# Four chained graph layers: the attention's target logits made from a gathered x2 row per edge instead of a per-node table

## The chip, the cores and the metric

The kernel runs on 1 core of one Trainium2 chip. The metric is the device time of one execution in microseconds, median of several runs. Everything is float32 unless said otherwise.

## What is computed

Four graph layers over 50,000 nodes with 128 features, and 25,000 edges (src, dst) with dst sorted. Each layer is pre-normed and residual:

```python
h = jnp.maximum(_layernorm(x), 0.0); x = x + L0(h, edges, edge_type)     # sums of messages, then a GRU cell
h = jnp.maximum(_layernorm(x), 0.0); x = x + L1(h, edges)                # relu((h + agg + mean) @ W)
h = jnp.maximum(_layernorm(x), 0.0); x = x + L2(h, edges)                # graph attention
h = jnp.maximum(_layernorm(x), 0.0); x = x + L3(h, edges)                # two SAGE convolutions
```

The change concerns the end of L1 and the start of L2, whose core is:

```python
xt = (x @ W.T + bias).reshape(n, H, C)               # H = 4 heads of C = 32
alpha_src = jnp.sum(xt * a_src, axis=-1)             # [n, 4]
alpha_dst = jnp.sum(xt * a_dst, axis=-1)             # [n, 4]
alpha = jax.nn.leaky_relu(alpha_src[row] + alpha_dst[col], 0.2)
# softmax of alpha over the edges of each target, messages xt[row] * alpha, summed per target
```

Here `x` is the normed h of the layer. alpha_src and alpha_dst are linear in h, so each is h times a 128x4 matrix plus a constant.

## The kernel before, in words

The nodes are 98 groups (GROUPS) of 512, each a [128, 4x128] tile in SBUF (W = 512 columns, 256 KB in memory). The edges are 196 columns (COLS) of 128, in 49 steps (STEPS) of four. The program is a chain of stages, each a block with an instruction stream per engine written out by hand, kept apart by semaphores inside and by a barrier at the end. Stages in order: first_edges, gru_nodes, edge_sums e1, gin_nodes, gat_rows, gat_weights, gat_sums, spread_nodes gn, edge_sums e3, spread_nodes s1, edge_sums e4, spread_nodes s2. All tables between stages (x1, q1, x2, ...) lie in device memory; the sums of edges stay in SBUF (`sums`).

gin_nodes (L1039 on) is the node side of layer 2: x2 = x1 + relu(q1 + spread sums + bias). Per group q: GpSimd copies four windows of `sums` into gin_win (L1108); TensorE multiplies them by w1 into gin_pW (L1230); ScalarE copies that to gin_zr (L1176); VectorE makes the 0/1 matrix gin_hot from the place table (L1118); TensorE writes the bias (L1237) and adds hot x zr (L1241) in gin_pB; VectorE adds q1 (L1125), then relu and x1 (L1128). SP loads x1 and q1 four groups ahead and stores x2. Beyond that, each group is normed here for the next layer: statistics and aggregates on VectorE (L1134, L1140), deviation on ScalarE (L1183), reciprocal and shift on VectorE (L1148, L1150), four normalising activations into gin_hn (L1191), four transposes into gin_pC (L1251), a copy to gin_hT (L1200), four products with w_ad into gin_pD (L1260), a copy to gin_ad (L1206), and a store of 8 KB into the table `ad` (L1085). The order on TensorE in the loop is window(q+1), turn_new(q-3), spread(q), targets(q-4):

```python
            for q in range(Q + 5):
                if q + 1 < Q:
                    window(q + 1)
                if 0 <= q - 3 < Q:
                    turn_new(q - 3)
                if q < Q:
                    spread(q)
                if 0 <= q - 4 < Q:
                    targets(q - 4)
```

gat_rows (L1274 on) is the edge side of the attention. GpSimd issues, for each of 196 columns, a gather of 128 source rows of x2 (512 bytes each, L1301) and a gather of 128 target rows of `ad` (16 bytes each, L1304). The source rows are normed and transposed once more and multiplied by w_cat (128x132: xt and alpha_src), with the bias of xt_bias, into gat_pX (L1383 to L1393); ScalarE keeps the result in `sums` (L1364). gat_weights then adds alpha_src and alpha_dst per head (L1465), applies the leaky relu (L1466) and forms the softmax over sorted segments.

Of the kernel before, what the change touches and what calls it, by code (L numbers as in the profile page):

```python
# [1035 lines left out]
def gin_nodes(nc, A, K):  # L1036

    S = K["sem"]
    with ExitStack() as st:  # L1039
        c = Ctx(nc, st)  # L1040
        IN, QN, WIDE = 11, 8, 4 * W
        x = c.sb("gin_x", [P, IN, W]); q1 = c.sb("gin_q1", [P, QN, W]); lr = c.sb("gin_place", [P, 2, WIDE], U8)
        win = c.sb("gin_win", [P, 2, W]); zr = c.sb("gin_zr", [P, 2, W]); pl = c.sb("gin_hot", [P, 2, W])
        hn = c.sb("gin_hn", [P, 2, W]); hT = c.sb("gin_hT", [P, 2, W]); ad = c.sb("gin_ad", [P, 3, GROUP * HEADS])
        bs = c.sb("gin_bn", [P, 2, GROUP, 6]); mv = c.sb("gin_mv", [P, 2, GROUP, 2]); sd = c.sb("gin_sd", [P, 2, GROUP])
        rs = c.sb("gin_rs", [P, 2, GROUP]); nm = c.sb("gin_nm", [P, 2, GROUP])
# [4 lines left out]
        pC = [c.ps(f"gin_pC{b}", [P, W]) for b in range(2)]; pD = c.ps("gin_pD", [P, 2, GROUP * HEADS]); pV = c.ps("gin_pV", [SPLIT, D])  # L1051
        Z = K["sums"]
        sx, sq, sl, so, sa = (S[m] for m in ("node_x_in", "pair_in", "place_in", "node_x_out", "gin_ad_out"))
# [4 lines left out]
        def _(sp):  # L1058
            def load(q):
                if q >= IN:  # L1060
                    sp.wait_ge(S["gin_hn"], q - IN + 1)
                    sp.wait_ge(so[(N0 + q - IN) % 3], 16 * ((N0 + q - IN) // 3 + 1))
# [20 lines left out]
            def store_ad(q):  # L1083
                sp.wait_ge(S["gin_ad"], q + 1)
                sp.dma_start(rows(K["ad"], q), ad[:, q % 3, :]).then_inc(sa[q % 3], 16)  # L1085

            for q in range(-4, Q + 6):
                if 0 <= q + 4 < Q:
                    if (q + 4) % 4 == 0:
                        load_places((q + 4) // 4)  # L1090
                    load(q + 4)
                if 0 <= q - 3 < Q:
                    store(q - 3)
                if 0 <= q - 6 < Q:
                    store_ad(q - 6)
            for k in range(3):
                sp.wait_ge(so[k], 16 * ((N0 + Q - 1 - k) // 3 + 1))
                sp.wait_ge(sa[k], 16 * ((Q - 1 - k) // 3 + 1))
# [13 lines left out]
        def _(v):  # L1112
# [17 lines left out]
            def stats(q):  # L1130
                b = q % 2
                v.wait_ge(S["node_xo"], N0 + q + 1)
                for j in range(GROUP):
                    ins = v.bn_stats(bs[:, b, j, :], tile(x[:, q % IN, :], j))  # L1134
                ins.then_inc(S["node_bn"], 1)
                v.wait_ge(S["node_bn"], N0 + q + 1)
                if q >= 2:
                    v.wait_ge(S["node_nm"], q - 1)
                for j in range(GROUP):
                    ins = v.bn_aggr(mv[:, b, j, :], bs[:, b, j, :])  # L1140
                ins.then_inc(S["node_mv"], 1)

            def scale(q):
                b = q % 2
                v.wait_ge(S["node_sd"], q + 1)
                if q >= 2:
                    v.wait_ge(S["gin_hn"], q - 1)
                v.reciprocal(rs[:, b, :], sd[:, b, :]).then_inc(S["node_rs"], 1)  # L1148
                v.wait_ge(S["node_rs"], q + 1)
                v.scalar_tensor_tensor(nm[:, b, :], mv[:, b, :, 0], -1.0, rs[:, b, :], ALU.mult, ALU.mult).then_inc(S["node_nm"], 1)  # L1150

# [8 lines left out]
            for q in range(Q + 2):  # L1160
                if q + 1 < Q:
                    places(q + 1)
                if 0 <= q - 2 < Q:
                    scale(q - 2)
                if 0 <= q - 1 < Q:
                    result(q - 1)
                    stats(q - 1)

        @block.scalar
        def _(act):  # L1170
            def window(q):
# [6 lines left out]
            def deviation(q):  # L1178
                b = q % 2
                act.wait_ge(S["node_mv"], N0 + q + 1)  # L1180
                if q >= 2:
                    act.wait_ge(S["node_rs"], q - 1)
                act.activation(sd[:, b, :], mv[:, b, :, 1], ACT.Sqrt, bias=K["eps"][:, 0:1]).then_inc(S["node_sd"], 1)  # L1183

            def normed(q):
                b = q % 2
                act.wait_ge(S["node_nm"], q + 1)
                if q >= 2:
                    act.wait_ge(S["gin_h_turned"], q - 1)
                for j in range(GROUP):  # L1190
                    ins = act.activation(tile(hn[:, b, :], j), tile(x[:, q % IN, :], j), ACT.Relu, bias=nm[:, b, j:j + 1],  # L1191
                                         scale=rs[:, b, j:j + 1])
                ins.then_inc(S["gin_hn"], 1)

            def turned(q):
                b = q % 2
                act.wait_ge(S["gin_h_turned"], q + 1)
                if q >= 2:
                    act.wait_ge(S["gin_ad_product"], q - 1)
                act.activation(hT[:, b, :], pC[b][:], ACT.Identity).then_inc(S["gin_hT"], 1)  # L1200

            def targets(q):
                act.wait_ge(S["gin_ad_product"], q + 1)
                if q >= 3:
                    act.wait_ge(sa[q % 3], 16 * (q // 3))
                act.copy(ad[:, q % 3, :], pD[:, q % 2, :]).then_inc(S["gin_ad"], 1)  # L1206

            for q in range(Q + 5):
                if q < Q:
                    window(q)  # L1210
# [734 lines left out]
```

## Time and profile before

| | |
|---|---|
| median of 3 runs | 3625.29 us (3623.47 to 3626.78) |
| the profiled execution's own time | 3623.55 us |
| its span, first to last instruction | 3621.7 us |
| mean granted TensorE clock | 0.877 |
| busy over the span | TensorE 2804 us, VectorE 2313, ScalarE 1935, GpSimd 2358 |
| gin_nodes | 1338 to 1718 us |
| gat_rows | 1718 to 2241 us |
| gat_weights | 2241 to 2313 us |

The busy figures are averages over twelve stages with different limits. A change is read in its own stage: which engine is never idle there, and what the others wait for. Times below count from the start of the span. PEld is the loading of weights on TensorE, which overlaps the matmuls; a float32 product of one 128x128 tile shows as two loads and two matmuls.

### The profile page before, as it was taken

The numbers are of one execution on the slowest core, as the hardware profiler recorded it, in microseconds if no ns is written. First come the engines' busy times: TensorE is split into PE (matmuls) and PEld (weight loads), VectorE is DVE, ScalarE is ACT, GpSimd is POOL, SyncE is SP. The second block draws the span as 40 slices with busy tenths as digits, with TensorE's granted clock in tenths as the row PEclk, the third lists the DMA queues.
The fourth block names the chain that finished last, engine by engine and source line by source line (L and its number), as shares of the span: only waits on it lengthen the run. The fifth ranks groups of instructions, "written<-read, shape, count | busy, mean of one in ns | idle before, by whom it ended". The sixth has DMA issues, their size and how long they took to land. (4 is left out here: it accounts for less than half of the span.)

```text
span 3621.7 us, 69005 instructions
## 1 busy us (share of the span) xinstructions
PE 2804.0 (77%) x17690; PEld 2229.9 (62%) x17690; DVE 2313.4 (64%) x8426; ACT 1934.9 (53%) x4321; POOL 2357.6 (65%) x3396
## 2 busy tenths in 40 slices
PE   6887999999967779998344443366556779989999
PEld 4664665666637768888232332255446769967799
DVE  7776777777754449997111112889995665556655
ACT  9994666666645548887222222128883326632233
POOL 6774888989977753442777774134447765577655
PEclk9998999999979989999555555569998999989999
DMA  2222444444438777775111110008887879999999
GB/s 70 63 55 81 155 151 152 155 151 153 152 106 262 247 231 242 239 239 163 26 26 27 27 27 20 0 1 304 317 297 236 253 234 317 320 330 347 326 320 321
DMA packets 414681, 646.77 MB, mean 179 GB/s; under 512 B 77941, under 2 KB 132034, under 8 KB 414290
## 3 DMA queue, kind: packets, MB, share of 16 engines
q1 hardware_dynamic: 376658, 577.66, 47.4%
q0 software_dynamic: 37632, 64.70, 7.1%
q8 instruction: 148, 2.42, 0.3%
q14 instruction: 243, 1.99, 0.2%
HBM read 358.62 MB, written 257.80 MB: 170 GB/s over the span
## 5 line engine op out<-in xcount | busy, mean ns | idle before, releaser
L854 POOL DMA_INDIRECT e_rows<-h,src_row x392 | 399.8, 1020 | 119.3 <-issue 115.3
L1677 POOL COPY s_win<-sums 128x128 f32 x784 | 197.3, 295 | 172.8 <-PE s_pW L1781 151.1
L1315 DVE BATCH_NORM_STATS2 gat_bn<-gat_rows_in 128x6 f32<-128x128 f32 x196 | 42.8, 281 | 414.2 <-DMA gat_rows_in<-x,src_row 414.2
L932 ACT ACTIVATE e_side_T<-e_pT 128x512 f32<-128x512 f32 x196 | 107.1, 595 | 361.1 <-PE e_pT L981 361.0
L887 DVE TENSOR_TENSOR sums<-sums,e_pS 128x128 f32 x588 | 169.7, 289 | 196.8 <-PE e_pS L973 116.0
L1108 POOL COPY gin_win<-sums 128x128 f32 x392 | 140.2, 399 | 224.9 <-PE gin_pW L1230 212.1
L1383 PE MATMUL gat_pT<-ident,gat_h 128*128 128x128 f32 x196 | 54.6, 434 | 298.2 <-ACT gat_h L1350 298.2
L973 PE MATMUL e_pS<-e_hot,e_rows 128*128 128x128 f32 x1176 | 172.4, 292 | 130.0 <-DMA e_rows<-h,src_row 99.8
L1301 POOL DMA_INDIRECT gat_rows_in<-x,src_row x196 | 195.3, 996 | 85.7 <-issue 59.4
L172 POOL DMA_INDIRECT e_rows<-in_x,src_row x196 | 199.5, 1018 | 72.0 <-issue 58.8
L973 PEld LDWEIGHTS e_pS<-e_hot,e_rows 128*128 128x128 f32 x1176 | 148.9, 198 | 152.0 <-DMA e_rows<-h,src_row 116.1
L854 POOL DMA_INDIRECT e_rows<-g,src_row x196 | 196.1, 1000 | 59.7 <-issue 56.9
L1304 POOL DMA_INDIRECT ad_edge<-ad,dst_row x196 | 195.2, 996 | 59.7 <-issue 59.7
L1383 PEld LDWEIGHTS gat_pT<-ident,gat_h 128*128 128x128 f32 x196 | 35.1, 217 | 307.6 <-ACT gat_h L1350 307.6
L1736 ACT ACTIVATE s_zr<-s_pW 128x512 f32<-128x512 f32 x196 | 117.1, 597 | 200.6 <-PE s_pW L1781 200.6
L1677 POOL COPY gn_win<-sums 128x128 f32 x392 | 122.6, 353 | 147.6 <-PE gn_pW L1779 137.9
L1791 PE MATMUL s_pB<-s_zr,s_hot 128*128 128x128 f32 x1568 | 207.9, 276 | 0.0
L1342 ACT ACTIVATE gat_sd<-gat_mv,eps 128x4 f32<-128x4 f32 x49 | 14.6, 298 | 353.2 <-DVE gat_mv L1319 353.2
L1791 PE MATMUL gn_pB<-gn_zr,gn_hot 128*128 128x128 f32 x784 | 116.0, 292 | 109.1 <-ACT gn_zr L1736 108.2
L1791 PEld LDWEIGHTS s_pB<-s_zr,s_hot 128*128 128x128 f32 x1568 | 191.7, 193 | 0.2 <-issue 0.2
L1687 DVE TENSOR_SCALAR s_hot<-s_place,row_no 128x512 f32<-128x512 uint8 x196 | 95.5, 488 | 146.7 <-PE s_pB L1791 131.1
L1791 PEld LDWEIGHTS gn_pB<-gn_zr,gn_hot 128*128 128x128 f32 x784 | 97.3, 195 | 132.2 <-ACT gn_zr L1736 132.2
(325 smaller groups left out, 9255.0 us busy)
## 6 DMA issues: line engine op xcount, KB each, us to landing
e_side_rows<-h SPq DMA_DIRECT2D x196, 256.0 KB, 4.4
gru_x<-in_x SPq DMA_DIRECT2D x98, 256.0 KB, 2.8
gru_win<-sums SPq DMA_DIRECT2D x392, 64.0 KB, 1.9
x<-gru_x SPq DMA_DIRECT2D x98, 256.0 KB, 2.2
h<-gru_h SPq DMA_DIRECT2D x98, 256.0 KB, 2.0
q<-e_side_out SPq DMA_DIRECT2D x98, 256.0 KB
gin_x<-x SPq DMA_DIRECT2D x98, 256.0 KB, 3.6
gin_q<-q SPq DMA_DIRECT2D x98, 256.0 KB, 4.8
```

The source lines that it names most:

```text
L172: pool.indirect_dma_start(g[:, k * GROUP + j, :], None, A["x"], bass.IndirectOffsetOnAxis(K["src_row"][:, i:i + 1], 0), bounds_check=NODES ...
L854: pool.indirect_dma_start(g[:, k * GROUP + j, :], None, table, bass.IndirectOffsetOnAxis(K["src_row"][:, i:i + 1], 0), bounds_check=NODES_ ...
L887: v.tensor_tensor(z, z, tile(pS[s % 2], j), ALU.add).then_inc(S["added"], 1)
L932: act.activation(sT[:, q % 2, :], pT[q % 2][:], ACT.Identity).then_inc(sT_s, 1)
L973: ins = pe.matmul(tile(pS[b], j), g[:, k * GROUP + j, :], tile(oh[:, b, :], j), start=True, stop=True)
L1108: ins = pool.tensor_copy(tile(win[:, q % 2, :], j), Z[:, bass.ds(at[j], P)])
L1301: pool.indirect_dma_start(g[:, k * GROUP + j, :], None, K["x2"], bass.IndirectOffsetOnAxis(K["src_row"][:, i:i + 1], 0), bounds_check=NODE ...
L1304: pool.indirect_dma_start(K["ad_edge"][:, i, :], None, K["ad"], bass.IndirectOffsetOnAxis(K["dst_row"][:, i:i + 1], 0), bounds_check=NODES ...
L1677: ins = pool.tensor_copy(tile(win[:, q % 2, :], j), Z[:, bass.ds(at[j], P)])
L1687: v.tensor_scalar(pl[:, q % 2, :], lr[:, m % 2, r * W:(r + 1) * W], K["row_no"][:, 0:1], None, ALU.is_equal).then_inc(hot_s, 1)
L1736: act.activation(zr[:, b, :], pW[b][:], ACT.Identity).then_inc(zr_s, 1)
L1791: ins = pe.matmul(tile(pB[b], j), tile(pl[:, b, :], j), tile(zr[:, b, :], j), start=True, stop=True)
```

## The change

It takes the norm, the transposes, the product with w_ad and the table `ad` out of gin_nodes, so that this stage only makes x2. In gat_rows the target gather fetches 512-byte rows of x2 as well; source and target tiles lie side by side (eight per step, BOTH), are normed and transposed together, and the target part is a third matmul into columns 128 to 131 of the same gat_pX, with four more columns of weights per edge tile. gat_weights then finds the sum already made. In gin_nodes SP loads five groups ahead instead of four and stores two behind instead of three. The spread stage gn takes over the semaphores of the norm from their start.

```diff
@@ gin_nodes
-        IN, QN, WIDE = 11, 8, 4 * W
+        IN, QN, WIDE = 12, 8, 4 * W
...
-            for q in range(-4, Q + 6):
-                if 0 <= q + 4 < Q:
-                    if (q + 4) % 4 == 0:
-                        load_places((q + 4) // 4)
-                    load(q + 4)
-                if 0 <= q - 3 < Q:
-                    store(q - 3)
-                if 0 <= q - 6 < Q:
-                    store_ad(q - 6)
+            for q in range(-5, Q + 3):
+                if 0 <= q + 5 < Q:
+                    if (q + 5) % 4 == 0:
+                        load_places((q + 5) // 4)
+                    load(q + 5)
+                if 0 <= q - 2 < Q:
+                    store(q - 2)
...
-            for q in range(Q + 2):
+            for q in range(Q + 1):
                 if q + 1 < Q:
                     places(q + 1)
-                if 0 <= q - 2 < Q:
-                    scale(q - 2)
-                if 0 <= q - 1 < Q:
+                if q >= 1:
                     result(q - 1)
-                    stats(q - 1)
...
-            for q in range(Q + 5):
+            for q in range(Q):
                 if q + 1 < Q:
                     window(q + 1)
-                if 0 <= q - 3 < Q:
-                    turn_new(q - 3)
-                if q < Q:
-                    spread(q)
-                if 0 <= q - 4 < Q:
-                    targets(q - 4)
+                spread(q)
@@ gat_rows
-                pool.indirect_dma_start(g[:, k * GROUP + j, :], None, K["x2"],
-                                        bass.IndirectOffsetOnAxis(K["src_row"][:, i:i + 1], 0),
-                                        bounds_check=NODES_PAD - 1, oob_is_err=False).then_inc(S["gathered"][k], 16)
-                pool.indirect_dma_start(K["ad_edge"][:, i, :], None, K["ad"],
-                                        bass.IndirectOffsetOnAxis(K["dst_row"][:, i:i + 1], 0),
-                                        bounds_check=NODES_PAD - 1, oob_is_err=False).then_inc(S["gat_targets"], 16)
-            pool.wait_ge(S["gat_targets"], 16 * COLS)
+                for m, row in enumerate((K["src_row"], K["dst_row"])):
+                    pool.indirect_dma_start(g[:, k * BOTH + m * GROUP + j, :], None, K["x2"],
+                                            bass.IndirectOffsetOnAxis(row[:, i:i + 1], 0),
+                                            bounds_check=NODES_PAD - 1, oob_is_err=False).then_inc(S["gathered"][k], 16)
...
-                for j in range(GROUP):
-                    ins = v.bn_stats(bs[:, b, j, :], g[:, k * GROUP + j, :])
+                for j in range(BOTH):
+                    ins = v.bn_stats(bs[:, b, j, :], g[:, k * BOTH + j, :])
...
-                act.activation(hT[:, s % 2, :], pT[s % 2][:], ACT.Identity).then_inc(S["gat_hT"], 1)
+                for m in range(2):
+                    ins = act.activation(hT[:, s % 2, m * W:(m + 1) * W], pT[s % 2][m][:], ACT.Identity)
+                ins.then_inc(S["gat_hT"], 1)
...
-                    pe.matmul(o, tile(hT[:, s % 2, :], j), K["w_cat"][:], start=True, stop=False)
-                    ins = pe.matmul(o, K["one3"][:], K["xt_bias"][:], start=False, stop=True)
+                    pe.matmul(o, tile(hT[:, s % 2, :], j), K["w_cat"][:], start=True, stop=False, skip_group_check=True)
+                    pe.matmul(o, K["one3"][:], K["xt_bias"][:], start=False, stop=False, skip_group_check=True)
+                    ins = pe.matmul(o[:, D:XT_W], tile(hT[:, s % 2, :], GROUP + j), K["w_ad"][:], start=False, stop=True,
+                                    skip_group_check=True)
@@ gat_weights
-            a_src = G[:, :, D:XT_W].rearrange("p (q c) h -> p h c q", c=2)
-            a_dst = K["ad_edge"][:].rearrange("p (q c) h -> p h c q", c=2)
+            both = G[:, :, D:XT_W].rearrange("p (q c) h -> p h c q", c=2)
             for h in range(H):
-                step(v.tensor_tensor(al[:, h, :, :], a_src[:, h, :, :], a_dst[:, h, :, :], ALU.add))
-            v.scalar_tensor_tensor(al[:], al[:], 0.2, al[:], ALU.mult, ALU.max).then_inc(S["gw_alpha"], 1)
+                ins = v.scalar_tensor_tensor(al[:, h, :, :], both[:, h, :, :], 0.2, both[:, h, :, :], ALU.mult, ALU.max)
+            ins.then_inc(S["gw_alpha"], 1)
```

Two places show the new order. On VectorE in gin_nodes, in the middle of the stage, one group before reads as follows (q is the tile of q1, hot and place those of the 0/1 matrix; the words in brackets are the semaphores waited for):

```order
L1118 TENSOR_SCALAR gin_hot<-gin_place,row_no 128x512 [waits node_spread,place_in0]
L1148 RECIPROCAL gin_rs<-gin_sd 128x4 [waits gin_hn,node_sd]
L1150 SCALAR_TENSOR_TENSOR gin_nm<-gin_mv,gin_rs 128x4 [waits node_rs]
L1125 TENSOR_TENSOR gin_q<-gin_q,gin_pB 128x512 [waits pair_in2,node_spread]
L1128 SCALAR_TENSOR_TENSOR gin_x<-gin_q,gin_x 128x512 [waits node_x_in0,gin_sum]
L1134 BN_STATS gin_bn<-gin_x 128x6 [waits node_xo]
L1134 BN_STATS gin_bn<-gin_x 128x6 x3
L1140 BN_AGGR gin_mv<-gin_bn 128x2 [waits node_nm,node_bn]
L1140 BN_AGGR gin_mv<-gin_bn 128x2 x3
```

and now, two groups of it:

```order
L1107 TENSOR_SCALAR gin_hot<-gin_place,row_no 128x512 [waits node_spread,place_in0]
L1114 TENSOR_TENSOR gin_q<-gin_q,gin_pB 128x512 [waits pair_in2,node_spread]
L1117 SCALAR_TENSOR_TENSOR gin_x<-gin_q,gin_x 128x512 [waits node_x_in0,gin_sum]
L1107 TENSOR_SCALAR gin_hot<-gin_place,row_no 128x512 [waits node_spread,place_in0]
L1114 TENSOR_TENSOR gin_q<-gin_q,gin_pB 128x512 [waits pair_in3,node_spread]
L1117 SCALAR_TENSOR_TENSOR gin_x<-gin_q,gin_x 128x512 [waits node_x_in1,gin_sum]
```

The wait for a value of ScalarE (node_sd) and the two for the norm are gone; what is left waits for TensorE, the loads and VectorE itself.

On TensorE in gat_rows, one step before (gat_h is the normed tile, gat_hT its transpose):

```order
L1383 MATMUL gat_pT<-ident,gat_h 128x128 [waits gat_hT,gat_normed]
L1383 MATMUL gat_pT<-ident,gat_h 128x128 x3
L1392 MATMUL gat_pX<-w_cat,gat_hT 128x132 [waits gat_kept,gat_hT]
L1393 MATMUL gat_pX<-xt_bias,one 128x132
L1392 MATMUL gat_pX<-w_cat,gat_hT 128x132
L1393 MATMUL gat_pX<-xt_bias,one 128x132
```

and now:

```order
L1281 MATMUL gat_pT<-ident,gat_h 128x128 [waits gat_hT,gat_normed]
L1281 MATMUL gat_pT<-ident,gat_h 128x128 x7
L1290 MATMUL gat_pX<-w_cat,gat_hT 128x132 [waits gat_kept,gat_hT]
L1291 MATMUL gat_pX<-xt_bias,one 128x132
L1292 MATMUL gat_pX<-w_ad,gat_hT 128x4
L1290 MATMUL gat_pX<-w_cat,gat_hT 128x132
L1291 MATMUL gat_pX<-xt_bias,one 128x132
L1292 MATMUL gat_pX<-w_ad,gat_hT 128x4
```

Eight transposes instead of four stand ahead of the products of the step before, and each of a step's four edge tiles has a third matmul.

## Rows read from the trace of the kernel before

**Rows 1.** Windows, four stages: length, busy PE PEld DVE ACT POOL, clock, DMA share, GB/s

```profile
1356.00:1696.00 340.00, 338.19 (x2701) 300.97 (x2700) 313.49 (x1224) 276.06 (x748) 134.66 (x372) 1.00 0.74 233
...
1718.00:2228.00 510.00, 219.91 (x756) 148.82 (x756) 76.42 (x480) 141.06 (x379) 390.38 (x392) 0.50 0.12 26
...
2310.00:2442.00 132.00, 86.52 (x392) 75.82 (x392) 109.39 (x394) 31.11 (x50) 51.58 (x49) 0.65 0.00 1
2442.00:2712.00 270.00, 158.12 (x1168) 134.75 (x1168) 251.43 (x1157) 231.07 (x575) 122.57 (x392) 0.98 0.86 305
```

**Rows 2.** Timeline of gin_nodes, one group on PEld: start, us, engine, line

```profile
1565.42 0.97 PEld L1230 LDWEIGHTS gin_pW<-w,gin_win 128*128 128x128 f32 x8
...
1566.31 0.47 PEld L1251 LDWEIGHTS gin_pC<-ident,gin_hn 128*128 128x128 f32 x4
...
1566.95 0.09 PEld L1237 LDWEIGHTS gin_pB<-gin_vw_wide,one 3*128 3x128 bf16 x1 [0.17 <-issue]
...
1567.27 0.97 PEld L1241 LDWEIGHTS gin_pB<-gin_zr,gin_hot 128*128 128x128 f32 x8 [0.23 <-issue]
...
1568.16 0.97 PEld L1260 LDWEIGHTS gin_pD<-w_ad,gin_hT 128*128 128x128 f32 x8
...
1569.05 0.97 PEld L1230 LDWEIGHTS gin_pW<-w,gin_win 128*128 128x128 f32 x8
```

**Rows 3.** Tiles gat_rows_in and ad_edge: gathers, min/median/max ns, first and last start

```profile
L1301 POOL DMA_INDIRECT gat_rows_in<-x,src_row x196: 992/997/1027, 1717.9 to 2225.2; - x196
...
L1304 POOL DMA_INDIRECT ad_edge<-ad,dst_row x196: 992/997/1006, 1719.2 to 2226.5; - x196
...
DMA to landing us min/median/max: 2.2/2.4/3.6
```

**Rows 4.** Timeline of gin_nodes, PEld in the first groups

```profile
1354.26 0.97 PEld L1241 LDWEIGHTS gin_pB<-gin_zr,gin_hot 128*128 128x128 f32 x8 [0.23 <-issue]
...
1355.15 0.97 PEld L1230 LDWEIGHTS gin_pW<-w,gin_win 128*128 128x128 f32 x8
...
1356.25 0.09 PEld L1237 LDWEIGHTS gin_pB<-gin_vw_wide,one 3*128 3x128 bf16 x1
```

**Rows 5.** Timeline of the end of gat_rows

```profile
2228.32 0.87 DVE L1315 BATCH_NORM_STATS2 gat_bn<-gat_rows_in 128x6 f32<-128x128 f32 x4 [8.92 <-DMA gat_rows_in<-x,src_row]
2229.23 0.38 DVE L1319 BATCH_NORM_AGGREGATE gat_mv<-gat_bn 128x2 f32<-128x6 f32 x4
...
2230.39 1.65 ACT L1350 ACTIVATE gat_h<-gat_rows_in,gat_nm,gat_rs 128x128 f32<-128x128 f32 x4 [0.45 <-DVE gat_nm L1329]
...
2232.09 1.11 PE L1383 MATMUL gat_pT<-ident,gat_h 128*128 128x128 f32 x4 [6.29 <-ACT gat_h L1350]
...
2240.62 0.67 ACT L1364 ACTIVATE sums<-gat_pX 128x264 f32<-128x264 f32 x2 [3.17 <-PE gat_pX L1393]
```

**Rows 6.** Windows of the last edge stage and the last spread stage

```profile
3230.00:3270.00 40.00, 36.29 (x259) 29.43 (x258) 28.21 (x81) 12.05 (x23) 30.55 (x32) 1.00 1.04 369
...
3500.00:3550.00 50.00, 50.00 (x450) 50.00 (x449) 30.41 (x57) 16.73 (x28) 28.32 (x112) 1.00 0.95 330
```

**Rows 7.** Timeline from the last spread of gin_nodes to the first gather

```profile
1700.80 0.97 PEld L1241 LDWEIGHTS gin_pB<-gin_zr,gin_hot 128*128 128x128 f32 x8 [0.43 <-ACT gin_zr L1176]
...
1709.88 1.83 PEld L1260 LDWEIGHTS gin_pD<-w_ad,gin_hT 128*128 128x128 f32 x8
...
1716.43 0.48 DVE L1879 MEMSET nought<- 128x512 f32 x1 [8.98 <-PEq L1039]
1717.90 1.03 POOL L1301 DMA_INDIRECT gat_rows_in<-x,src_row  x1 [26.32 <-SPq L1284]
```

**Rows 8.** DMA issues: KB each, median us from issue to landing

```profile
x<-gin_x SPq DMA_DIRECT2D x98, 256.0 KB, 3.5
```

**Rows 9.** Timeline of the start of gat_weights, VectorE

```profile
2247.80 2.14 DVE L1465 TENSOR_TENSOR gw_alpha<-sums,ad_edge 128x196 f32<-128x196 f32 x4
2249.97 0.98 DVE L1466 SCALAR_TENSOR_TENSOR gw_alpha<-gw_alpha 128x784 f32<-128x784 f32 x1
```

More of the change, by code:

```diff
@@ L1050, in gin_nodes @@
         pW = [c.ps(f"gin_pW{b}", [P, W]) for b in range(2)]; pB = [c.ps(f"gin_pB{b}", [P, W]) for b in range(2)]
-        pC = [c.ps(f"gin_pC{b}", [P, W]) for b in range(2)]; pD = c.ps("gin_pD", [P, 2, GROUP * HEADS]); pV = c.ps("gin_pV", [SPLIT, D])
+        pV = c.ps("gin_pV", [SPLIT, D])
         Z = K["sums"]
-        sx, sq, sl, so, sa = (S[m] for m in ("node_x_in", "pair_in", "place_in", "node_x_out", "gin_ad_out"))
+        sx, sq, sl, so = (S[m] for m in ("node_x_in", "pair_in", "place_in", "node_x_out"))
         block = st.enter_context(nc.Block())
@@ L1176, in window @@
                 act.activation(zr[:, b, :], pW[b][:], ACT.Identity).then_inc(S["node_zr"], 1)
[L1178 to L1206, printed above, removed]
-            for q in range(Q + 5):
-                if q < Q:
-                    window(q)
-                if 0 <= q - 2 < Q:
-                    normed(q - 2)
-                if 0 <= q - 3 < Q:
-                    turned(q - 3)
-                if 0 <= q - 4 < Q:
-                    targets(q - 4)
-                if 0 <= q - 1 < Q:
-                    deviation(q - 1)
         @block.tensor
         def _(pe):
-            ident = K["ident"]
             def window(q):
@@ L1243, in spread @@
                 ins.then_inc(S["node_spread"], 1)
-            def turn_new(q):
-                b = q % 2
-                pe.wait_ge(S["gin_hn"], q + 1)
-                if q >= 2:
-                    pe.wait_ge(S["gin_hT"], q - 1)
-                for j in range(GROUP):
-                    ins = pe.transpose(tile(pC[b], j), tile(hn[:, b, :], j), ident[:])
-                ins.then_inc(S["gin_h_turned"], 1)
-            def targets(q):
-                b = q % 2
-                pe.wait_ge(S["gin_hT"], q + 1)
-                if q >= 1:
-                    pe.wait_ge(S["gin_ad"], q)
-                for j in range(GROUP):
-                    ins = pe.matmul(pD[:, b, j * HEADS:(j + 1) * HEADS], tile(hT[:, b, :], j), K["w_ad"][:], start=True, stop=True)
-                ins.then_inc(S["gin_ad_product"], 1)
             pe.wait_ge(S["gin_v3"], 1)
@@ L1266, in _ @@
             pe.wait_ge(S["gin_bias"], 1)
[L1267 removed]
+            for q in range(Q):
                 if q + 1 < Q:
                     window(q + 1)
[L1270 to L1275 removed]
+                spread(q)
 def gat_rows(nc, A, K):
@@ L1348, in normed @@
                     act.wait_ge(S["gat_turned"], s - 1)
-                for j in range(GROUP):
-                    ins = act.activation(tile(h[:, b, :], j), g[:, k * GROUP + j, :], ACT.Relu, bias=nm[:, b, j:j + 1],
+                for j in range(BOTH):
+                    ins = act.activation(tile(h[:, b, :], j), g[:, k * BOTH + j, :], ACT.Relu, bias=nm[:, b, j:j + 1],
                                          scale=rs[:, b, j:j + 1])
@@ L1381, in turn @@
                     pe.wait_ge(S["gat_hT"], s - 1)
-                for j in range(GROUP):
-                    ins = pe.transpose(tile(pT[s % 2], j), tile(h[:, s % 2, :], j), K["ident"][:])
+                for j in range(BOTH):
+                    ins = pe.transpose(tile(pT[s % 2][j // GROUP], j % GROUP), tile(h[:, s % 2, :], j), K["ident"][:])
                 ins.then_inc(S["gat_turned"], 1)
@@ L1710, in scale @@
                 b = q % 2
[L1711 removed]
+                v.wait_ge(sd_s, q + 1)
                 if q >= 2:
@@ L1873, in program @@
             c2 = Ctx(nc, s2)
-            K["ad_edge"] = c2.sb("ad_edge", [P, COLS, HEADS]); K["weight"] = c2.sb("edge_weight", [P, COLS, HEADS])
+            K["weight"] = c2.sb("edge_weight", [P, COLS, HEADS])
             K["nought"] = c2.sb("nought", [P, W])
```

69 lines of the change are left out of this document (17 added, 52 removed).

## The prediction

> **What bounds the kernel now.** I read three things in this order: the busy time by stage, to find the stages that the change touches and what fills them; then the order of time inside one group of each, to see who waits for whom; last the ends of the stages, because every stage ends in a barrier and its drain is paid in full.
>
> The node stage of layer 2 (gin_nodes) ran 340 us of its length with TensorE busy 338 us, at a granted clock of 1.00 (2.4 GHz), while VectorE was busy 313 us, ScalarE 276 us, and the DMA engines 0.74 of the time at 233 GB/s [rows 1]. So it is bound by TensorE, with VectorE close behind. One group of four node tiles takes 3.63 us (1565.42 to 1569.05), and the starts of its weight loads divide it up: 0.89 us for the window product, 0.64 for the transposes into gin_pC, 0.32 for the bias matmul, 0.89 for the spread, 0.89 for the product into gin_pD [rows 2]. The idle time of the other engines in that stage costs nothing.
>
> The edge stage of the attention (gat_rows) is another matter: 510 us in which TensorE is busy 220 us at clock 0.50 (1.2 GHz), VectorE 76, ScalarE 141, the DMA engines 0.12, and GpSimd issues 392 gathers [rows 1]. 510 / 392 = 1.30 us per gather. A gather of 512-byte rows takes GpSimd 997 ns, one of 16-byte rows also 997 ns [rows 3]; the rest of the 1.30 us is issue. So this stage is bound by the number of gathers, not by what they carry.
>
> **The change, part by part.**
>
> *TensorE in gin_nodes.* Each of 98 groups loses the transposes (0.64 us) and the product (0.89 us). What is left is the window product, the bias and the spread. Followed directly by the bias, the window took 1.10 us rather than 0.89 in the first groups, before the pipeline was full (1355.15 to 1356.25) [rows 4]. So TensorE's new period is 1.10 + 0.32 + 0.89 = 2.31 us.
>
> *VectorE, ScalarE, GpSimd there.* VectorE was busy 313.5 us in 340 / 3.63 = 93.7 groups, 3.35 us each. It loses four statistics (0.87 us) and four aggregates (0.38 us; sizes as in the edge stage [rows 5]), and so keeps at most 2.10 us, below 2.31. The loop from VectorE to ScalarE and back (mean, deviation, reciprocal) is gone with them. ScalarE keeps one copy of the window. Both stay hidden behind TensorE; if TensorE were faster than 2.1 us, VectorE would be next. GpSimd's window copies are unchanged: 134.7 us in the window, 1.4 us a group [rows 1].
>
> *DMA in gin_nodes.* The small store of ad (8 KB) goes; x1 in, q1 in, x2 out and a quarter of a 256 KB place table stay, 851,968 bytes a group. These now have to move in 2.31 us, 369 GB/s. This is what is late next. Rows of the same kernel that show how much can be had: the spread stage gn (from 2442) moves the same bytes per group at 305 GB/s with the engines 0.86 busy [rows 1], 355 at a full share, 2.40 us; the last stage 330 GB/s at 0.95 [rows 6], 347 at a full share, 2.46 us; the last edge stage really moved 369 GB/s [rows 6], 2.31 us. Between TensorE's 2.31 and the dearest of these, 2.46, I take the middle, 2.39 us; both ends are kept for the range. The Trainium skill ("DMA: Bandwidth & Descriptors", section "Specifications") gives some 358 GB/s as a core's share of HBM and its section "Bandwidth" about 425 for large transfers of a core alone; by the first the group would take 2.38 us, by the second TensorE's period would hold. The rows above lie around the first, and 369 GB/s is already over it.
>
> *The start and end of gin_nodes.* The second group's spread starts at 1354.26 [rows 4] after the bias has been computed, and the change leaves all before it alone. The last spread starts at 1700.80 [rows 7], 96 groups later at 3.61 us. Now it starts at 1354.26 + 96 x 2.39 = 1583.7. After it three more rounds of norm, transposes and product used to drain: 17.1 us to the first gather at 1717.90 [rows 7]. Now there follow the spread itself (1.16 us), the vector work (at most 2.1), the store's landing (3.5 [rows 8]), and 1.5 from the memset between the stages to the first gather (1716.43 to 1717.90 [rows 7]): the first gather comes at 1583.7 + 1.2 + 2.1 + 3.5 + 1.5 = 1592.0, that is **125.9 us earlier**.
>
> *Gathers in gat_rows.* There are still 392 of them, one queue, the same order of source then target. Only their size changes, from 16 to 512 bytes a row for half of them, and the rows say that this costs GpSimd nothing [rows 3]. They carry 64 KB per 1.30 us, 50 GB/s, on DMA engines that were 0.12 busy. So 0 us, by the fact that the source gathers already do this. Consumers per step of 10.4 us: VectorE doubles from 1.6 us, ScalarE's activations go from 1.65 to 3.3 us plus a second copy, TensorE gets 4 more transposes (1.1 us) and 4 products with w_ad. The last are a price from the drain of gin_nodes at the low clock: 1.83 us for four [rows 7]. TensorE then has 219.9 / 49 = 4.5 + 1.1 + 1.8 = 7.4 us a step, hidden in 10.4. What would be paid without this cover: nothing at all until a consumer passes 10.4 us. Buffers come free five steps behind, so GpSimd doesn't wait either.
>
> *The end of gat_rows.* Here there is no cover. Before: last statistics at 2228.32, last copy into sums at 2240.62 [rows 5]. Now the last data come one gather later (1.3 us), statistics and aggregates take 1.25 more, activations 1.65 more, transposes 1.1 more, and since two steps of products stand behind them, 2 x 1.83 = 3.7 more for w_ad: **+9.0 us**. The low end is +5: the granted clock was 0.65 on average in gat_sums (from 2310), where TensorE was busy 87 of 132 us, so part of the longer burst may run at 2.4 GHz [rows 1]; in gat_rows itself it never rose above 0.50, hence I take 9.
>
> *gat_weights.* Four additions (2.14 us) and one scalar_tensor_tensor over 784 columns (0.98 us) [rows 9] become four of 196 columns without a wait between them. One addition of that size took 2.14 / 4 = 0.53 us: four about 2.1, so **-1.0 us**. ad_edge's final wait goes with nothing behind it.
>
> *Everything after.* The norm of gn only counts its semaphores from another start: 0.
>
> **Sum.** -125.9 + 9.0 - 1.0 = -118 us. The profiled execution took 3623.55 us (span 3621.7): 3505.6. The median of the runs is 1.7 us higher, and so is my forecast: **3507 us**. What the measurement can tell from no change is about 0.2%, 7 us.
>
> **Rivals.**
>
> *A. Another 0.37 us a group.* The spread stage gn carries the same bytes and takes 270 / 98 = 2.76 us [rows 1]. If its rate were the DMA's and not its own loop's, gin_nodes would run at 2.76: 96 x 0.37 = 35 us more, 3542. Against it: there VectorE was busy 251 of 270 us, a bound of its own, and other stages moved more bytes per us. For it: two loads per group share a queue with the store, at most four of each outstanding.
>
> *B. DMA is no limit.* Period 2.31, 7.7 us less, and the low end of the tail, 4 less: 3495.
>
> *C. Slower: target gathers become transfers that GpSimd waits for.* Destinations are sorted, so the 128 rows of one gather lie close together or are the same row. If such a 512-byte gather held the queue until it had landed, at the 2.4 us that a target gather's landing takes [rows 3], 196 x (2.4 - 1.3) = 216 us would be added: 3507 + 216 = 3723. It decides from 1.3 + 118 / 196 = 1.9 us per target gather. Against it: today's target gathers land in 2.4 us and yet are issued 1.3 apart, and 50 GB/s is little.
>
> *D. Slower gathers beside a busier VectorE.* If the four more statistics and aggregates of each step kept GpSimd from building its descriptors for as long as they run, 49 x (0.87 + 0.38) = 61 us would come on top: 3568. Against it: beside the 196 statistics of today the longest source gather took 1027 ns, the median 997 [rows 3]. The Trainium skill ("SBUF — State Buffer", section "SBUF: two separate sides") says that VectorE in a two-port mode locks GpSimd out of the ports through which it writes descriptors; by it the gathers would grow, and the trace so far bears out nothing of it.
>
> *E. The stage does not follow TensorE*, since some wait that I don't see (gin_sum before the next bias, the store's semaphore) keeps the period near 3.6. Then only drain and tails change, about 0: 3625. The waits in the code are two groups old, so this is unlikely.
>
> **How the numbers follow.** Forecast, with B as its low side and 2.46 us as its high side (3495 to 3514): 0.78. A, or something between it and the forecast: 0.15. C: 0.02. D: 0.02. E: 0.02, the rest unnamed. The range reaches from B over most of the way to A: 3494 to 3538. Faster by over 0.2%: 0.95; within: 0.02; slower: 0.03.
>
> **What would show it.** In the changed profile: gin_nodes between 225 and 245 us of spreads, TensorE's share there over 0.9 with clock 1.00, or else waits for gin_q / gin_x DMAs; DMA share near 1 and GB/s near 355; VectorE about 2.1 us a group. The gathers of dst_row at 997 ns and 1.30 apart, gat_rows about 510 + 9 us. The forecast is wrong if groups take over 2.55 us, if a gather exceeds 1.4 us, or if some stage after gat_weights changes length.

## The result, and the profile after the change

The changed kernel takes 3493.73 us (median of 4 runs, 3490.81 to 3495.16); the kernel before took 3626.03 us beside it (4 runs, 3623.47 to 3629.06). The ratio is 0.9627, interval 0.9608 to 0.9645. It is 132 us faster where 118 were forecast, and 0.3 us below the low end of the range (3494). The direction was right, and so was what bounds each stage; the price of the DMA term was wrong, and the range with it. By how little the range was missed is a matter of chance: the same kernel timed again in another session took 3495.73 us (experiment 9), which lies inside it.

The profiled execution took 3493.05 us, span 3491.1. First the windows, which answer to [rows 1] (length; busy PE, PEld, DVE, ACT, POOL with counts; clock, DMA share, GB/s):

```profile
1360.00:1560.00 200.00, 200.00 (x1481) 169.81 (x1480) 154.56 (x262) 51.96 (x87) 129.84 (x348) 1.00 1.02 373
...
1580.00:2088.00 508.00, 339.16 (x1301) 268.60 (x1302) 127.56 (x864) 237.66 (x618) 389.19 (x391) 0.50 0.19 51
2310.00:2580.00 270.00, 157.75 (x1163) 134.56 (x1164) 250.11 (x1148) 229.85 (x571) 123.17 (x392) 0.98 0.85 304
```

The three stretches are gin_nodes, gat_rows and gn. In gin_nodes TensorE is never idle, VectorE is busy 155 of 200 us, and the DMA engines deliver 373 GB/s at a share of busy time that reads 1.02. In gat_rows TensorE went from 43% to 67% busy and stayed at clock 0.50. The spread stage gn is what it was.

The timeline of TensorE's weight loads in the middle of gin_nodes (start, us, engine, line), which answers to [rows 2]:

```profile
1440.73 0.97 PEld L1161 LDWEIGHTS gin_pB<-gin_zr,gin_hot 128*128 128x128 f32 x8 [0.23 <-issue]
1441.62 0.97 PEld L1150 LDWEIGHTS gin_pW<-w,gin_win 128*128 128x128 f32 x8
1442.71 0.09 PEld L1157 LDWEIGHTS gin_pB<-gin_vw_wide,one 3*128 3x128 bf16 x1
1443.03 0.97 PEld L1161 LDWEIGHTS gin_pB<-gin_zr,gin_hot 128*128 128x128 f32 x8 [0.23 <-issue]
```

Spread 0.89, window 1.09, bias 0.32: 2.30 us a group, TensorE's own 2.31 of the forecast almost to the hundredth. In the whole stretch from 1360 to 1560 no engine waits for a load.

The end of the stage (timeline, all engines), which answers to [rows 7]:

```profile
1573.17 0.97 PEld L1161 LDWEIGHTS gin_pB<-gin_zr,gin_hot 128*128 128x128 f32 x8 [0.23 <-issue]
...
1574.37 0.69 DVE L1114 TENSOR_TENSOR gin_q<-gin_q,gin_pB 128x512 f32<-128x512 f32 x1
...
1575.09 0.69 DVE L1117 SCALAR_TENSOR_TENSOR gin_x<-gin_q,gin_x 128x512 f32<-128x512 f32 x1
1578.39 0.48 DVE L1777 MEMSET nought<- 128x512 f32 x1 [2.61 <-PEq L1039]
...
1579.87 1.03 POOL L1201 DMA_INDIRECT gat_rows_in<-x,src_row  x1 [11.29 <-SPq L1182]
```

From the start of the last spread there are 1.20 us of the spread itself, 1.41 of vector work, 2.61 until the store has landed and the barrier is passed, and 1.48 to the first gather: 6.70 us.

The gathers, which answer to [rows 3] (duration ns minimum/median/maximum, first and last start), and the idle time of GpSimd before them with its cause:

```profile
L1201 POOL DMA_INDIRECT gat_rows_in<-x,src_row x196: 992/997/1027, 1579.9 to 2087.1; - x196
L1201 POOL DMA_INDIRECT gat_rows_in<-x,dst_row x196: 992/997/1007, 1581.2 to 2088.4; - x196
its engine sat idle before it (us, times) until:
...
  issue: 119.1, 391
```

A target gather of 128 rows of 512 bytes costs GpSimd what one of 16 bytes did, and from the first to the last gather 508.5 us pass as before.

The end of gat_rows and the start of gat_weights (timeline), which answer to [rows 5, 9]:

```profile
2091.65 1.65 DVE L1211 BATCH_NORM_STATS2 gat_bn<-gat_rows_in 128x6 f32<-128x128 f32 x8 [7.92 <-DMA gat_rows_in<-x,dst_row]
2093.33 0.64 DVE L1215 BATCH_NORM_AGGREGATE gat_mv<-gat_bn 128x2 f32<-128x6 f32 x8
...
2094.78 3.18 ACT L1246 ACTIVATE gat_h<-gat_rows_in,gat_nm,gat_rs 128x128 f32<-128x128 f32 x8 [0.47 <-DVE gat_nm L1225]
...
2098.02 1.97 PE L1281 MATMUL gat_pT<-ident,gat_h 128*128 128x128 f32 x8 [3.71 <-ACT gat_h L1246]
...
2099.78 0.65 PE L1290 MATMUL gat_pX<-w_cat,gat_hT 128*128 128x132 f32 x2
...
2110.91 0.67 ACT L1262 ACTIVATE sums<-gat_pX 128x264 f32<-128x264 f32 x2 [4.88 <-PE gat_pX L1292]
...
2117.89 1.77 DVE L1364 SCALAR_TENSOR_TENSOR gw_alpha<-sums 128x196 f32<-128x196 f32 x4
2119.71 1.31 PEld L1413 LDWEIGHTS gw_pA<-ident,gw_alpha 128*98 128x98 f32 x7 [8.93 <-DVE gw_alpha L1364]
```

From the last statistics it goes to ScalarE, to the eight transposes, and only then do two steps of products run, 2099.78 to 2110.9. With these rows the whole difference can be laid out, each place as the prediction cut it:

| place | before | after | difference | forecast |
|---|---|---|---|---|
| second group's spread starts | 1354.26 | 1353.37 | -0.9 | 0 |
| from there 96 groups | 346.5 | 219.8 | -126.7 | -117.1 |
| last spread to first gather | 17.1 | 6.7 | -10.4 | -8.8 |
| first to last gather | 508.6 | 508.5 | -0.1 | 0 |
| last gather to end of last copy into sums | 14.8 | 23.2 | +8.4 | +9.0 |
| from there to the transposes of gw_alpha | 9.7 | 8.1 | -1.6 | -1.0 |
| all after it | 1370.7 | 1371.4 | +0.7 | 0 |
| span | 3621.7 | 3491.1 | -130.6 | -117.9 |

(In the kernel before, the last gather starts at 2226.5, the last copy ends at 2241.3 and the transposes of gw_alpha start at 2251.0.) Three quarters of the miss, 9.6 of 12.7 us, stands in one row: 2.29 us a group instead of 2.39. It is 2.30 us all through the stage, and 1.40 for the last group, which has no further window behind it. That is rival B, "DMA is no limit", whose price was 3495.

### The profile page after: what moved, and what is told of

The parts are those of the page before. It is cut to its first block and busy times, and to the rows that moved or that the text cites. A ratio compares the mean times of both kernels' runs of the same rounds, so it can differ in the third digit from the quotient of the medians.

```text
span 3491.1 us, 65843 instructions
## 1 busy us (share of the span) xinstructions
PE 2796.3 (80%) x17102; PEld 2226.7 (64%) x17102; DVE 2210.3 (63%) x7837; ACT 1803.9 (52%) x3880; POOL 2359.5 (68%) x3396
## 5 line engine op out<-in xcount | busy, mean ns | idle before, releaser
L1211 DVE BATCH_NORM_STATS2 gat_bn<-gat_rows_in 128x6 f32<-128x128 f32 x392 | 80.6, 278 | 364.3 <-DMA gat_rows_in<-x,dst_row 364.3
L1281 PE MATMUL gat_pT<-ident,gat_h 128*128 128x128 f32 x392 | 96.4, 428 | 178.2 <-ACT gat_h L1246 178.2
L1201 POOL DMA_INDIRECT gat_rows_in<-x,dst_row x196 | 195.2, 996 | 59.7 <-issue 59.7
L1635 ACT ACTIVATE s_zr<-s_pW 128x512 f32<-128x512 f32 x196 | 117.1, 597 | 201.4 <-PE s_pW L1680 201.4
L1281 PEld LDWEIGHTS gat_pT<-ident,gat_h 128*128 128x128 f32 x392 | 76.9, 224 | 182.9 <-ACT gat_h L1246 182.9
L512 POOL TENSOR_TENSOR gru_rs<-gru_var,gru_minus_half 128x8 f32<-128x8 f32 x104 | 171.5, 1649 | 8.7 <-DVE gru_var L582 8.7
```

The source lines that it names most:

```text
L512: pool.tensor_tensor(rs[:, b, :, :], ve[:, b, :, :], half[:], ALU.pow).then_inc(S["gru_rs0"], 1)
L1201: pool.indirect_dma_start(g[:, k * BOTH + m * GROUP + j, :], None, K["x2"], bass.IndirectOffsetOnAxis(row[:, i:i + 1], 0), bounds_check=NO ...
L1281: ins = pe.transpose(tile(pT[s % 2][j // GROUP], j % GROUP), tile(h[:, s % 2, :], j), K["ident"][:])
L1635: act.activation(zr[:, b, :], pW[b][:], ACT.Identity).then_inc(zr_s, 1)
```

## Experiments

All are edits of the changed kernel, timed beside the kernel before. "Period" is the time from the second group's spread to the last group's, over 96 groups, in the profiled run. Differences of the total in us are against the 3493.73 above, which was measured in another session; the ratios are against the kernel before in the same one.

**1. Less to load (e3_quarter_q1).** From the ninth group on only 32 of the 128 partitions of q1 are loaded; the others keep what an earlier group left, so x2 is made with stale q1 there.

```diff
-                sp.dma_start(q1[:, q % QN, :], rows(K["q1"], q)).then_inc(sq[q % 4], 16)
+                n = P if q < QN else 32
+                sp.dma_start(q1[0:n, q % QN, :], rows(K["q1"], q)[0:n, :]).then_inc(sq[q % 4], 16)
```

> The changed kernel, but from the ninth group of gin_nodes on only 32 of 128 partitions of q1 are loaded (64 KB instead of 256 KB a group; the other partitions keep old values, so the sums there are not the reference's). Theory P (TensorE's 2.30 us a group is the bound and DMA only runs close behind): the group stays at 2.30 us, the total at 3494 us, within 4. Rival D (DMA at about 370 GB/s is the bound and TensorE's share only looks full): 655,360 bytes take 1.77 us, so the period falls to VectorE's 2.0 us or less and the total to about 3465 us.

Measured: 3494.98 us (3490.54 to 3499.22), ratio 0.9634 [0.961, 0.9657]. The spreads run from 1355.38 to 1575.18, 219.80 us, in the changed kernel 219.80. Its window in the stage:

```profile
1360.00:1560.00 200.00, 200.00 (x1481) 169.81 (x1480) 154.60 (x262) 51.95 (x88) 129.65 (x349) 1.00 0.86 287
```

With 23% fewer bytes to move (287 GB/s instead of 373, landing of q1 4.3 us instead of 5.8) nothing is gained: the busy times are those of the changed kernel. DMA does not hold this stage back; TensorE bounds it.

**2 and 3. More to load (e2_quarter_load, e1_more_load).** One more load a group into a tile that nothing reads, 64 KB or 256 KB.

```diff
...
+                if q >= 4:
+                    sp.wait_ge(S["gin_more_in"][q % 4], 16 * (q // 4))
+                sp.dma_start(more[:, q % 4, :], rows(K["h1"], q)).then_inc(S["gin_more_in"][q % 4], 16)
...
```

(in e2_quarter_load with [0:32] on both sides)

> The changed kernel with one more load of 64 KB a group of gin_nodes (32 partitions of h1 into a tile that nobody reads), 917,504 bytes a group. Theory P with room in the DMA engines up to 385 GB/s (the best window before): 2.38 us a group, +8 us, 3502. With room to 425 GB/s or more: nothing, 3494. Rival D (374 GB/s is all there is): 2.45 us, +15 us, 3509.

> The changed kernel with one more load of 256 KB a group of gin_nodes (h1, read by nobody), 1,114,112 bytes a group. Here DMA must be the bound under every theory, and the period gives its limit: at 385 GB/s 2.89 us, +57 us, 3551; at 425 GB/s 2.62 us, +31 us, 3525; at 374 GB/s 2.98 us, +66 us, 3560.

Measured: with 64 KB 3501.49 us (3500.89 to 3507.03), ratio 0.9655 [0.9633, 0.9678], +8, period 2.385; with 256 KB 3538.5 (3536.08 to 3543.21), ratio 0.9758 [0.9731, 0.9786], +45, period 2.73. The windows of e2_quarter_load and of e1_more_load:

```profile
1360.00:1560.00 200.00, 193.98 (x1432) 164.03 (x1430) 147.89 (x251) 50.17 (x84) 116.90 (x336) 1.00 1.04 372
```

```profile
1360.00:1560.00 200.00, 177.72 (x1244) 149.52 (x1243) 128.22 (x220) 44.15 (x74) 95.03 (x294) 0.95 1.05 396
```

The DMA's part of the view over 1360 to 1560, of e1_more_load:

```profile
DMA packets 43310, 79.10 MB, mean 396 GB/s; under 512 B 4809, under 2 KB 4809, under 8 KB 43285
...
gin_x<-x SPq DMA_DIRECT2D x71, 256.0 KB, 8.8
```

(the last figure is its landing in us). Its only DMA wait there (sum in us, times, longest):

```profile
DVE gin_hot L1112 <- DMA gin_place<-place_d: 55.7, 15, 4.8
```

and that of e2_quarter_load:

```profile
DVE gin_hot L1112 <- DMA gin_place<-place_d: 30.8, 13, 3.4
```

TensorE does fall idle now (busy 178 us of 200 with 256 KB more, 194 with 64 KB more), and what is waited for is the one load that is asked for latest, the place table. With 256 KB more the rate stands at 396 GB/s over 200 us, between the two that were set down (385 and 425), which I take as the limit for this mix of transfers: 6% above what the changed kernel asks for. It has room, but little. With 64 KB more the stage already waits for single late loads although the mean is only 372; the total that was set down for a limit of 385 GB/s (3502) came out, but not by a rate of 385.

**4. TensorE shorter (e4_no_bias).** The bias matmul is left out, and so the bias is missing from x2.

```diff
-                pe.matmul(pB[b][:], K["one3"][:], vw_wide[:], start=True, stop=False, skip_group_check=True)
...
-                    ins = pe.matmul(tile(pB[b], j), tile(pl[:, b, :], j), tile(zr[:, b, :], j), start=False, stop=True,
+                    ins = pe.matmul(tile(pB[b], j), tile(pl[:, b, :], j), tile(zr[:, b, :], j), start=True, stop=True,
```

> The changed kernel without the bias matmul of gin_nodes (the bias is left out of x2), which takes 0.51 us of TensorE's 2.30 a group. Theory P with a DMA limit of 385 GB/s: 2.21 us a group, -9 us, 3485. If DMA had room to 435 GB/s, VectorE's three operations (1.9 us with their gaps) would be next: about 1.96 us, -33 us, 3461. Rival D: no change, 3494.

Measured: 3479.14 us (3474.97 to 3491.08), ratio 0.9596 [0.957, 0.9622], 15 us less, between the 9 and the 33 that were set down; period 2.11. Away from waits a group takes 1.78 us (spreads at 1352.98 and 1354.76), so the bias held 0.51 us of TensorE, of which its own row shows 0.39; only 0.18 were gained. VectorE's timeline shows what is waited for next:

```profile
1440.52 0.48 DVE L1107 TENSOR_SCALAR gin_hot<-gin_place,row_no 128x512 f32<-128x512 uint8 x1
1442.24 0.51 DVE L1107 TENSOR_SCALAR gin_hot<-gin_place,row_no 128x512 f32<-128x512 uint8 x1
1443.99 0.52 DVE L1107 TENSOR_SCALAR gin_hot<-gin_place,row_no 128x512 f32<-128x512 uint8 x1
1447.41 0.49 DVE L1107 TENSOR_SCALAR gin_hot<-gin_place,row_no 128x512 f32<-128x512 uint8 x1 [1.58 <-DMA gin_place<-place_d]
```

Every fourth group waits some 1.6 us for its place table, while 387 GB/s move over the 200 us. Either the rate is the limit, or the place load is asked for too late.

**5. The same with places earlier (e9_no_bias_3places).** A third buffer for the place table, which is loaded four groups earlier; the bias is left out as in 4. (The waits that go with the third buffer are not shown.)

```diff
-        x = c.sb("gin_x", [P, IN, W]); q1 = c.sb("gin_q1", [P, QN, W]); lr = c.sb("gin_place", [P, 2, WIDE], U8)
+        x = c.sb("gin_x", [P, IN, W]); q1 = c.sb("gin_q1", [P, QN, W]); lr = c.sb("gin_place", [P, 3, WIDE], U8)
...
-                    if (q + 5) % 4 == 0:
-                        load_places((q + 5) // 4)
+                    if q == -5:
+                        load_places(0)
+                    if (q + 5) % 4 == 0 and 4 * ((q + 5) // 4 + 1) < Q:
+                        load_places((q + 5) // 4 + 1)
```

> The kernel without the bias matmul of gin_nodes (bias left out of x2), with a third buffer for the place table, so that its 256 KB load is issued four groups earlier. Without that buffer the stage ran at 2.13 us a group, 395 GB/s, and VectorE waited 1.6 us for the place table in every fourth group. Theory L (the lateness of one load was the limit, not the rate): the wait goes and the group falls to VectorE's 1.9 us, 448 GB/s, -20 us against the kernel without bias, about 3459. Theory R (about 397 GB/s is all the DMA engines give here): 2.13 to 2.15 us as before, 3479, and the wait moves to the loads of x1 and q1.

Measured: 3490.87 us (3478.61 to 3502.14), ratio 0.9605 [0.9572, 0.9638], period 2.08. From its waits between 1360 and 1560:

```profile
DVE gin_q L1118 <- DMA gin_q<-q: 21.0, 39, 1.5
```

The wait for places is gone and one for q1 has taken its place. The 0.03 us a group that the period gains stand at the start of the stage, where more is loaded ahead: in the middle, over the 44 groups from the 41st on, a group takes 2.21 us here and 2.19 in e4_no_bias. So it is the rate, 389 to 395 GB/s here in stretches of 40 us from 1360 to 1520, and not the lateness of one load.

The total does not show this: 3490.87 stands against 3479.14 of e4_no_bias, but the two come from different sessions, and against the kernel before in their own their ratios are 0.9605 and 0.9596 with intervals that overlap almost wholly. The profiled runs do differ, in stages that the edit does not touch. These are the windows of gn, first here, then in e4_no_bias:

```profile
2297.00:2585.00 288.00, 171.84 (x1176) 147.32 (x1176) 255.60 (x1177) 235.34 (x585) 117.76 (x392) 0.93 0.81 290
```

```profile
2297.00:2571.00 274.00, 159.86 (x1176) 136.13 (x1176) 255.51 (x1178) 236.37 (x585) 122.36 (x392) 0.98 0.86 304
```

The same work takes 14 us longer, at a lower granted clock, and VectorE waits 19 us for the store of gn_h instead of 6. Whether the edit has any part in that stays open.

**6. The norm on VectorE and ScalarE alone (e5_norm_only).** gin_nodes gets its statistics, deviation, reciprocal and normalising activations back as in the kernel before, but no transposes, products and store; nothing reads the result.

```diff
...
+                if 0 <= q - 2 < Q:
+                    scale(q - 2)
...
+                    stats(q - 1)
...
```

> The changed kernel with the norm put back into gin_nodes on VectorE and ScalarE (statistics, aggregates, deviation, reciprocal, shift, four normalising activations into gin_hn), read by nobody; the transposes and the product with w_ad stay away from TensorE. It tells whether the gain came from TensorE's work alone. Theory P': both parts were needed, since VectorE's 3.35 us a group stood close behind TensorE's 3.63: a group of 3.3 to 3.45 us, +100 to +112 us, about 3600. Rival (TensorE's two terms alone made the gain): 2.30 us a group, 3494.

Measured: 3609.78 us (3606.8 to 3613.54), ratio 0.994 [0.992, 0.996]: 116 us of the 132 are gone again, a little more than expected; period 3.45. Its window in the stage:

```profile
1360.00:1560.00 200.00, 136.40 (x980) 112.22 (x979) 192.06 (x754) 139.64 (x347) 69.41 (x232) 1.00 0.75 248
```

and its largest waits on TensorE and ScalarE between 1400 and 1600:

```profile
PEld gin_pB L1213 <- ACT gin_zr L1169: 80.8, 58, 1.7
PE gin_pB L1213 <- ACT gin_zr L1169: 63.6, 58, 1.4
ACT gin_sd L1176 <- DVE gin_mv L1133: 58.0, 58, 1.2
```

TensorE is busy 68% only, and VectorE 96%: ScalarE waits once a group for the variance and so comes late with the window's copy. Lifting TensorE's half of the norm alone, together with the new edge side, gives 16 us by these medians and 22 (14 to 29) by the ratio. In the trace the first gather comes at 1694.8, 23 us earlier than before the change, and the edge side takes about 7 of them back. "VectorE close behind" had to be taken at its word: the gain needed both halves to go.

**7. TensorE longer (e6_turns).** Four transposes of constants into a spare tile stand between window and bias of each group.

```diff
+                for j in range(GROUP):
+                    pe.transpose(tile(pC, j), K["w1"][:], K["ident"][:])
```

> The changed kernel with four transposes of a constant tile a group on TensorE in gin_nodes, between window and bias, read by nobody. Theory P: TensorE's period grows to 0.89 + 0.64 + 0.32 + 0.89 = 2.74 us, +0.44 x 97 = +43 us, 3537. Rival D (DMA is the bound, TensorE has slack): less than half of that.

Measured: 3537.38 us (3535.51 to 3539.92), ratio 0.9741 [0.9707, 0.9775]: +44; period 2.73. Its window:

```profile
1360.00:1560.00 200.00, 200.00 (x1536) 171.08 (x1536) 130.12 (x220) 43.60 (x74) 109.14 (x293) 1.00 0.90 313
```

What is put on TensorE comes out in full, while every other engine and the DMA rate (313 GB/s) are further from full than in the changed kernel.

**8. The new edge side under the old node side (e10_edge_side_alone).** gin_nodes as before the change, gat_rows and gat_weights as after it; the table ad is written and not read.

> The kernel before with the edge side of the change alone: gat_rows gathers x2 for the targets and makes their part per edge, gat_weights is the new one; gin_nodes still makes norm, product and the table ad, which nobody reads. It gives the price of the change's second half, by the trace +8.3 us at the end of gat_rows and -1.4 us in gat_weights: +7 us against before, ratio 1.002. Rival: the 512-byte gathers cost something elsewhere (a later stage, the start), and the price is 15 us or more.

Measured: 3636.12 us (3627.85 to 3653.38, 12 runs) beside 3626.36, ratio 1.0015 [0.9992, 1.0038]. The interval holds the expected price, none, and nearly twice as much, but not the 15 us or more of the rival (ratio 1.0041). The trace is sharper. Its last target gathers and its last copies into sums:

```profile
L1304 POOL DMA_INDIRECT gat_rows_in<-x,dst_row x196: 996/1000/1005, 1721.7 to 2229.7; - x196
```

```profile
2252.13 0.67 ACT L1365 ACTIVATE sums<-gat_pX 128x264 f32<-128x264 f32 x2 [4.88 <-PE gat_pX L1395]
```

From the last gather to the end of the last copy these are 23.1 us, in the kernel before 14.8; the start of gat_weights gives back 0.9. In the changed kernel itself the two are +8.4 and -1.6: the change buys its 138 us with about 7.

**9. A shorter tail (e7_products_first, once more as e7_again).** In gat_rows the products of a step go ahead of the transposes of the next, and ScalarE copies the transposes before it starts on the next deviation and keeps the products one step earlier. TensorE's part of the edit:

```diff
...
+            for s in range(STEPS + 1):
+                if s >= 1:
+                    product(s - 1)
                 if s < STEPS:
                     turn(s)
-                if 0 <= s - 1 < STEPS:
-                    product(s - 1)
```

> The changed kernel with the order in gat_rows turned round: ScalarE copies the transposes of step s-1 before it works on step s, TensorE makes the products of step s-1 before the transposes of step s, and ScalarE keeps them one step earlier. In the middle of the stage nothing changes, since GpSimd's 392 gathers of 1.30 us set it; at its end only one step of products (5.5 us) stands behind the last transposes instead of two. Expected -5.5 us, 3488; the end of gat_rows 16.5 us after the last statistics instead of 22. Rival: the end is set by something else (the last landing, the keep), and nothing changes.

Measured: 3490.74 us (3485.0 to 3496.73), ratio 0.9614 [0.9588, 0.964]. So it was run again, beside the changed kernel itself:

> The kernel of e7_products_first once more beside the changed kernel on one chip. Its trace showed 25.5 us from the last gather to the first operation on alpha instead of 29.5. Expected: 4 us less than the changed kernel of the same job, 3490.

> The changed kernel once more, on the same chip as e7_again, so that the two can be compared: 3494 us, ratio 0.963.

Measured: 3493.34 us (3489.21 to 3496.32, ratio 0.961 [0.9581, 0.964]) with, 3495.73 (3490.64 to 3499.99, ratio 0.9622 [0.9593, 0.9652]) without: 2.4 us, inside the spread, so the times don't tell them apart. The traces do: from the start of the last gather to the start of the last copy into sums 18.7 us pass instead of 22.7 (2093.7 to 2112.4, and 2089.0 to 2111.7). It is 4 us and not the 5.5 of a step of products, because the last step now stands in a chain (timeline of TensorE in e7_again):

```profile
2103.21 1.97 PE L1281 MATMUL gat_pT<-ident,gat_h 128*128 128x128 f32 x8 [2.11 <-ACT gat_h L1246]
...
2106.36 0.81 PE L1290 MATMUL gat_pX<-w_cat,gat_hT 128*128 128x132 f32 x2 [1.17 <-ACT gat_hT L1255]
```

TensorE waits after its transposes for ScalarE's copies, a wait that the products of the step before used to fill. I count this version as no proven gain.

## Why the prediction was wrong, step by step

**What bounds the kernel.** Right. Both stages were bound as read, by TensorE and by the number of gathers; e6_turns and e3_quarter_q1 show the first for the changed kernel too.

**TensorE's period.** Right: 1.10 + 0.32 + 0.89 foretold, 1.09 + 0.32 + 0.89 found. The first groups of the trace, before the old pipeline had filled, showed an order of instructions that was not there in the middle, and it was the order of the changed kernel.

**The DMA term: the step that failed.** "Between TensorE's 2.31 and the dearest of these, 2.46, I take the middle, 2.39 us": a DMA price of 0.08 us a group, where the changed kernel paid none (2.30, with no wait for a load). Each upper figure divided a stage's GB/s by its share, as if a share of 1 were the end and the scale even. It is neither: the share reads 0.86 at 287 GB/s (e3_quarter_q1) and also at 305 [rows 1], 0.95 at 330 [rows 6], 1.02 at 373, where no load is late, 1.04 at 372 (e2_quarter_load), where single ones are, and 1.05 at 396. The 2.46 came from the last spread stage, where TensorE is busy 50.00 of 50 us [rows 6], and the 2.40 from gn, where VectorE is busy 251 of 270 [rows 1]: those rows were of stages that an engine holds, and said nothing of the DMA's limit. The one row with the demand in question, 369 GB/s in the last edge stage [rows 6], said that it can be had, and had to outweigh the two. Of the two figures of the Trainium skill ("DMA: Bandwidth & Descriptors") neither was met: the 358 GB/s of "Specifications", a core's share, is passed by the 373 held for 200 us and by the 396 of e1_more_load, and the 425 of "Bandwidth" was not reached as a mean of any window read here. (Some 29 of the 373 are the place table, where the same 2 KB for four groups are read again for each of 128 partitions; without it the two rates are 344 and 372, so only e1_more_load passes 358 on both counts.) The skill's estimate was no term of the sum; the middle was my own.

**The range.** Its low end stood on B's price, 3495: TensorE's period, and the tail of gat_rows at its low end of +5. B came true and its price was met within 2 us, but in part by luck. The tail cost 8.4, 3.4 more than B had counted, and the end of the kernel 0.7; against that stood the shorter period (2.0), the drain (1.6), the start of the stage (0.9) and gat_weights (0.6), for none of which B had a low side. Had the tail been the 5 of B's price, the range would have been missed by 4 us and not by 0.3. B was the low side of the forecast and had none of its own.

**The drain.** Two sizes off, both the safe way: vector work 1.41 us, not 2.1 (with the norm gone nothing stands between the two operations), and the store's landing with the barrier 2.6, not 3.5. The 3.5 was the median over the stage, with other transfers under way. The last store of a stage has the queue to itself, and so came quicker, although the median in the changed kernel has grown to 5.4.

**VectorE, ScalarE, GpSimd hidden.** Right: VectorE is busy 154.56 us in 200 / 2.30 = 87 groups, 1.78 us each (at most 2.10 foretold). That TensorE and not VectorE holds the stage is shown by e6_turns.

**Gathers.** Right to 0.1 us: neither C nor D happened. The longest source gather beside twice as many statistics is still 1027 ns, and so the rule of the Trainium skill ("SBUF — State Buffer", section "SBUF: two separate sides") does not show here.

**Tail of gat_rows and gat_weights.** Right within 0.6 us each: +8.4 for +9.0, -1.6 for -1.0. The clock stayed at 0.50 through the longer burst too, as the forecast took it and its low end did not.

**Everything after.** +0.7 us, which no step of the forecast or experiment accounts for.

**Rivals.** A (2.76 us a group, as gn) fell: the same bytes move in 2.29, so gn's pace is not the DMA's. VectorE is busy 250 of 270 us there; what else holds gn was not tested. E fell with the period. B held.

## What to carry to other kernels

When work is taken off the bound engine, take that engine's own new period as the likeliest, and let another resource set it only where a row shows that resource at its end: a wait for it, not a rate in a stage that something else bounds. Look at the engine that is close behind before counting the gain: here the TensorE half alone was worth 16 to 22 of 132 us. And work moved from nodes into a stage that is bound by the number of gathers was free in its middle here and paid once, at the drain, because no consumer passed the 10.4 us of a step's gathers.

## What was not expected of the hardware

- The DMA engines of one core delivered 373 GB/s for 200 us with no wait, and 396 GB/s with waits. The share of busy time passes 1 (1.02, 1.05) and is not proportional to the rate: neither a share near 1 nor one above it told that the limit was reached. Landing of a 256 KB load grew with the demand: 4.5 us at 287 GB/s, 5.6 at 373, 8.8 at 396.
- An indirect gather of 128 rows costs GpSimd 997 ns and 0.30 us of issue in these stages, for rows of 16 bytes as for 512.
- TensorE in gat_rows, 339 us busy of 508 in bursts of some 7.5 us (1.97 of transposes, 5.5 of products), had a granted clock of 0.50 (1.2 GHz) throughout; gn, with 158 us busy of 270, has 0.98. The busy share alone does not tell the level.
- A bias matmul of three rows in bfloat16 between float32 products costs 0.51 us of TensorE where its own row shows 0.39.
